# Attention maxima: split on GpSimd and brought into the query stack through DRAM

## What was changed

GpSimd reads `minus_max` itself, as soon as the maxima of a pair of heads are there, and writes the high part (a sum with zeros, rounded to the narrower type) and the low part (the difference) into `max_parts`, which now has the queries on partitions. SyncE stores it to a DRAM tensor, waits for the store, and loads it from there into the rows of `q_stack`, in one load of two rows for each side. The "max" item is gone from TensorE, VectorE and the turns of the PSUM banks. The copy of v moves into the same GpSimd loop.

```diff
-        max_parts = ... [UNITS, 2, PARTS, P], F32R
+        max_parts = ... [P, 2, HPS, QT, PARTS, 2], F32R
...
-                if s == 5 and 0 <= n + 1 < HALVES:
-                    out.append((s, "max", None))
...
# SyncE
-                    sp.wait_ge(item_done, start_of(J, r) + max_item(r) + 1)
+                    sp.wait_ge(max_split, HPS * (n + 2))
+                    sp.dma_start(max_dram[nxt, :, :, :, :].rearrange("h (t q) s i -> q (h t) (s i)", q=P),
+                                 max_parts[:, nxt, :, :, :, :].bitcast(F32).rearrange("q h t s i -> q (h t) (s i)")
+                                 ).then_inc(max_stored, 16)
+                    sp.wait_ge(max_stored, 16 * (n + 2))
                     for side in range(2):
-                        for s in range(PARTS):
-                            row = side * ROW_TILE + ROWS + s
-                            dst = m.q_stack[row:row + 1, (r + 1) % 4, :, :].bitcast(F32)
-                            sp.dma_start(dst.rearrange("o h (t q) -> o (h t) q", q=P),
-                                         max_parts[side * SIDE:(side + 1) * SIDE, nxt, s, :].bitcast(F32)
-                                         ).then_inc(max_loaded[nxt], 16)
+                        row = side * ROW_TILE + ROWS
+                        dst = m.q_stack[row:row + PARTS, (r + 1) % 4, :, :].bitcast(F32)
+                        sp.dma_start(dst.rearrange("s h q -> s (h q)"),
+                                     max_dram[nxt, :, :, :, side].rearrange("h q s -> s (h q)"),
+                                     allow_slow_non_contiguous=True).then_inc(max_loaded[nxt], 16)
...
# GpSimd
+                    for pair in range(HPS):
+                        count = HPS * (n + 1) + pair + 1
+                        pool.wait_ge(item_done, start_of(J, r) + pair * maxima_of_next(r))
...
+                        pool.tensor_tensor(high, new, m.zeros[:, 0:SIDE].rearrange("p (i t) -> p i t", i=2), ALU.add).then_inc(max_high, 1)
+                        pool.wait_ge(max_high, count)
+                        pool.tensor_tensor(low, new, high.bitcast(F32), ALU.subtract).then_inc(max_split, 1)
...
# TensorE
-                    ins = pe.transpose(banks[0:UNITS, 0, 0:P], minus_max[:, half_r % 2, :], m.ident[:, :])
...
# VectorE
+                        if s == KT // 2 and unit < SIDE and not (isinstance(J, int) and n < 0):
+                            dve.wait_ge(max_split, HPS * (n + 1))
...
-                        ge(dve, max_loaded[par], MAX_LOADS * (2 * J + (r + 1) // 2))
-                        row = banks[0:UNITS, 0, 0:P]
-                        chain.then(dve.tensor_copy(max_parts[:, par, 0, :], row))
-                        dve.tensor_tensor(max_parts[:, par, 1, :], row, max_parts[:, par, 0, :].bitcast(F32),
-                                          ALU.subtract).then_inc(item_done, 1)
```

More of the change, by code:

```diff
@@ L152, in __init__ @@
         self.ones = sb("ones_row", [1, P])
+        self.zeros = sb("zeros", [P, HG * HQ // P // 2])
         self.psum = ctx.enter_context(nc.psum_tensor("psum", [P, 8, 512], F32))
@@ L195, in _ @@
             dve.memset(m.ones[:, :], 1.0)
+            dve.memset(m.zeros[:, :], 0.0)
             dve.memset(m.k_stack[32:64, :, :, :].bitcast(F32), 1.0)
@@ L513, in projection, with attention @@
     return {"gpsimd": gpsimd, "vector": vector, "run": run}
-def attention(nc, m, layer, stacks, nxt, loads=None):
+def attention(nc, m, layer, stacks, nxt, max_dram, loads=None):
     shared = layer == 1
@@ L525, in attention @@
     SIDE = UNITS // 2
-    MAX_LOADS = 16 * 2 * PARTS
+    MAX_LOADS = 16 * 2
     HEAD_AT = (1, 3, 0, 2)
@@ L538, in attention @@
         dve_steps = sem("dve_steps_att")
+        max_high, max_split = sem("max_high"), sem("max_split")
+        max_stored = sem("max_stored")
         probs = [m.scratch[:, i * HG * HQ:(i + 1) * HG * HQ].rearrange("p (h q) -> p h q", h=HG)
@@ L544, in attention @@
         minus_max = ctx.enter_context(nc.sbuf_tensor(f"minus_max_{layer}", [P, 2, UNITS], F32))
-        max_parts = ctx.enter_context(nc.sbuf_tensor(f"max_parts_{layer}", [UNITS, 2, PARTS, P], F32R))
+        max_parts = ctx.enter_context(nc.sbuf_tensor(f"max_parts_{layer}", [P, 2, HPS, QT, PARTS, 2], F32R))
         inverse = ctx.enter_context(nc.sbuf_tensor(f"inverse_{layer}", [P, 2, UNITS], F32))
@@ L622, in ring, with out_at, maxima_of_next @@
             return [(s, kind, unit, base + i, (starts[r] + i) % 2) for i, (s, kind, unit) in enumerate(shape)]
-        def out_item(r):
+        def out_at(r):
             return [i for i, it in enumerate(items(r)) if it[1] == "out"][0]
-        def max_item(r):
-            return [i for i, it in enumerate(items(r)) if it[1] == "max"][0]
+        def maxima_of_next(r):
+            return len([it for it in items(r) if it[0] < KT // 2])
         block = ctx.enter_context(nc.Block())
@@ L661, in _, with v_copy @@
         def _(pool):
-            def v_copy(J, r):
-                ge(pool, pv_done, (2 * J + r - 1) * 2 * KT)
+            def v_copy(J, g):
                 if shared:
-                    b = (2 * J + r) // (GROUPS // B)
+                    b = (2 * J + g) // (GROUPS // B)
                     src = m.v[:, bass.ds(b * (GROUPS // B), 1), :, 0:DH].rearrange("p o t (h d) -> p (o t) h d", h=1)
@@ L669, in v_copy, with period, of_pair @@
                 else:
-                    src = m.v[:, bass.ds(2 * J + r, 1), :, :].rearrange("p o t (h d) -> p (o t) h d", h=HG)
-                pool.tensor_copy(m.v_group[:, r % 2, :, :, 0:DH], src).then_inc(v_ready, 1)
+                    src = m.v[:, bass.ds(2 * J + g, 1), :, :].rearrange("p o t (h d) -> p (o t) h d", h=HG)
+                pool.tensor_copy(m.v_group[:, g % 2, :, :, 0:DH], src).then_inc(v_ready, 1)
+            def period(J, r):
+                n = PER * J + r
+                static = isinstance(J, int)
+                if r % 2 == 0 and (not static or (n >= 2 and n // 2 + 1 < GROUPS)):
+                    pool.wait_ge(pv_done, n * KT)
+                    v_copy(J, r // 2 + 1)
+                if not static or 0 <= n + 1 < HALVES:
+                    par = (r + 1) % 2
+                    ge(pool, max_loaded[par], MAX_LOADS * (2 * J + (r + 1) // 2))
+                    for pair in range(HPS):
+                        count = HPS * (n + 1) + pair + 1
+                        pool.wait_ge(item_done, start_of(J, r) + pair * maxima_of_next(r))
+                        def of_pair(ap):
+                            return ap.rearrange("p (i h t) -> p i h t", i=2, h=HPS)[:, :, pair, :]
+                        high, low = (max_parts[:, par, pair, :, i, :].rearrange("p t i -> p i t") for i in range(PARTS))
+                        new = of_pair(minus_max[:, par, :])
+                        pool.tensor_tensor(high, new, m.zeros[:, 0:SIDE].rearrange("p (i t) -> p i t", i=2), ALU.add).then_inc(max_high, 1)
+                        pool.wait_ge(max_high, count)
+                        pool.tensor_tensor(low, new, high.bitcast(F32), ALU.subtract).then_inc(max_split, 1)
             v_copy(0, 0)
             v_copy(0, 1)
-            with pool.Fori(1, GROUPS // 2) as J:
-                v_copy(J, 0)
-                v_copy(J, 1)
+            loop(pool, period)
             nxt["gpsimd"](pool, "early")
@@ L696, in unit_half, with out_item @@
                     ins.then_inc(item_full, 1)
[L698 to L702, removed]
-                    ins = pe.transpose(banks[0:UNITS, 0, 0:P], minus_max[:, half_r % 2, :], m.ident[:, :])
[L705 to L709, removed]
+            def out_item(J, r, index, slot, half_r):
+                ge(pe, item_done, index - 1)
+                pe.wait_ge(zt_ready, PER * J + r)
+                for t in range(QT):
+                    ins = pe.transpose(m.psum[:, S_BANK + 2 * slot, t * P:(t + 1) * P],
+                                       zt[half_r % 2][:, t * P:(t + 1) * P], m.ident[:, :])
                 ins.then_inc(item_full, 1)
@@ L761, in period @@
                     for _, kind, unit, index, slot in here:
-                        if kind == "max":
-                            front = todo[[x[1] for x in todo].index("max") - 1]
-                            item(J, r, kind, index, slot, r + 1, front[0] < KT // 2)
                         if kind == "out":
-                            item(J, r, kind, index, slot, r - 1)
+                            out_item(J, r, index, slot, r - 1)
                     if not shared and r == HALVES - 1 and s == 4:
@@ L785, in take_out @@
                 if not (isinstance(J, int) and n - 3 < 0):
-                    act.wait_ge(item_done, start_of(J, r) - 2 * FULL + out_item(LOOP_FROM) + 1
-                                if not isinstance(J, int) else starts[n - 2] + out_item(n - 2) + 1)
+                    act.wait_ge(item_done, start_of(J, r) - 2 * FULL + out_at(LOOP_FROM) + 1
+                                if not isinstance(J, int) else starts[n - 2] + out_at(n - 2) + 1)
```

(20 more changed lines are left out.)

## The computation

```python
x = x + ln(attention_0(ln(x)))      # 16 heads of 16, q, k and v per head, output matrix
x = x + ln(experts(ln(x)))          # 8 experts of 256 x 256, top 2 of 10 gates
x = x + ln(attention_1(ln(x)))      # 16 query heads of 16, one shared k and v
x = x + ln(spectral(ln(x)))         # FFT over features, a complex matrix, inverse FFT

# inside an attention layer
attn = softmax(einsum('nqhd,nkhd->nqkh', q, k) * scale, over k)
z = einsum('nqkh,nkhd->nqhd', attn, v)
```

## Where the time went without the edit

| | before |
|---|---|
| time, median of three runs | 2158.34 us |
| the profiled execution, its own time | 2179.29 us |
| span of its profile | 2177.3 us |
| TensorE (PE) busy | 2067.2 us, 95% |
| VectorE (DVE) busy | 1656.5 us, 76% |
| ScalarE (ACT) busy | 1305.3 us, 60% |
| GpSimd (POOL) busy | 196.6 us, 9% |
| mean granted TensorE clock | 0.934 |

### Profiler output for the unedited kernel

The page is one execution under the profiler, slowest core; times in us unless marked ns, Lnnn a source line. Parts: engine busy times, 40 slices in busy tenths (PEclk is TensorE's granted clock), DMA queues, the critical chain, the costliest instruction groups (busy, mean ns, idle before and its releaser), DMA issues. The chain is left out here.

```text
span 2177.3 us, 37712 instructions
## 1 busy us (share of the span) xinstructions
PE 2067.2 (95%) x10928; PEld 973.4 (45%) x10928; DVE 1656.5 (76%) x2591; ACT 1305.3 (60%) x2516; POOL 196.6 (9%) x414
## 2 busy tenths in 40 slices
PE   7999999999999999799999889999999999999897
PEld 4543333333333333588888443333333333333254
DVE  5358888888888885478778568888888888789153
ACT  2307777777777777433332217777777777677554
POOL 2100000000000000132232100000000000000055
PEclk9959999999999999999999978999999999999557
DMA  8611111121112110000000241111112111110001
GB/s 282 221 31 30 31 37 30 41 40 31 36 30 50 30 30 1 1 1 0 0 0 1 102 114 31 37 31 37 30 30 51 30 38 30 30 37 16 1 20 58
DMA packets 59402, 91.32 MB, mean 42 GB/s; under 512 B 13353, under 2 KB 28338, under 8 KB 59314
## 3 DMA queue, kind: packets, MB, share of 16 engines
q1 hardware_dynamic: 58354, 89.50, 17.0%
q10 hardware_dynamic: 960, 0.85, 0.1%
HBM read 59.37 MB, written 29.88 MB: 41 GB/s over the span
## 5 line engine op out<-in xcount | busy, mean ns | idle before, releaser
L830 DVE TENSOR_REDUCE minus_max<-psum 128x1 f32<-128x1024 f32 x1024 | 1207.0, 1219 | 183.7 <-PE psum L691 183.5
L803 ACT ACTIVATE scratch<-psum 128x512 f32<-128x512 f32 x2048 | 1067.8, 604 | 417.8 <-PE psum L737 406.5
L737 PE MATMUL psum<-q_stack,k_stack 50*128 50x512 f32 x2048 | 807.0, 475 | 21.8 <-ACT scratch L803 21.2
L691 PE MATMUL psum<-k_stack,q_stack 48*128 48x512 f32 x2048 | 694.3, 451 | 39.5 <-DVE minus_max L830 22.8
L720 PE MATMUL psum<-scratch,v_group 128*32 128x512 f32 x4096 | 566.2, 626 | 4.2
L691 PEld LDWEIGHTS psum<-k_stack,q_stack 48*128 48x128 f32 x2048 | 323.9, 194 | 521.3 <-DVE minus_max L830 416.8
L737 PEld LDWEIGHTS psum<-q_stack,k_stack 50*128 50x128 f32 x2048 | 342.3, 189 | 218.0 <-ACT scratch L803 200.5
L992 PE MATMUL psum<-expert_w_sb,scratch 128*128 128x256 f32 x1024 | 236.2, 382 | 0.1
L992 PEld LDWEIGHTS psum<-expert_w_sb,scratch 128*128 128x128 f32 x1024 | 189.8, 190 | 29.1 <-DVE scratch L1223 3.3
L671 POOL COPY v_group<-v_res 128x512 f32 (+1 forms) x32 | 19.5, 614 | 1403.1 <-PE psum L720 1350.2
L720 PEld LDWEIGHTS psum<-scratch,v_group 128*32 128x32 f32 x4096 | 83.4, 109 | 140.0 <-ACT scratch L803 71.0
(11 more groups left out here) (119 smaller groups left out, 1266.6 us busy)
## 6 DMA issues: line engine op xcount, KB each, us to landing
q_stack<-q_parts SPq DMA_DIRECT2D x384, 64.0 KB, 2.2
k_stack<-k_parts SPq DMA_DIRECT2D x192, 128.0 KB, 4.2
q_parts<-scratch SPq DMA_DIRECT2D x16, 1024.0 KB, 4.2
k_parts<-scratch SPq DMA_DIRECT2D x8, 1024.0 KB, 4.4
x_res<-in_x SPq DMA_DIRECT2D x8, 512.0 KB, 7.0
q_stack<-max_parts SPq DMA_DIRECT2D x256, 4.0 KB
out<-x_res SPq DMA_DIRECT2D x8, 512.0 KB, 2.9
expert_w_sb<-in_expert_w SPq DMA_DIRECT2D x2, 1024.0 KB
```

Source lines behind the costliest of these rows:

```text
L691: ins = pe.matmul(m.psum[:, S_BANK + 2 * slot + kh, :], m.q_stack[rows, half_r % 4, pair, t * P:(t + 1) * P], m.k_stack[rows, half_r // 2 ...
L737: pe.matmul(m.psum[:, ST_BANK + i % ST_BANKS, :], m.k_stack[rows, r // 2 % 2, h // 2, s * P:(s + 1) * P], m.q_stack[rows, r % 4, h // 2, : ...
L803: act.activation(probs[s % P_SLOTS][:, h, :], m.psum[:, ST_BANK + i % ST_BANKS, :], ACT.Exp, scale=SCALE).then_inc(exp_done, 1)
L830: dve.tensor_reduce(minus_max[:, par, unit:unit + 1], banks, AX.XY, ALU.max, negate=True).then_inc(item_done, 1)
```

## Expected

The loads of the maxima rows were to decide: a half grows from 22 to 37.4 us, 15.4 us more in about 62 halves, so 2158 + 955 = 3113 us; predicted 3100 us, 2120 to 4000 us in 8 of 10 cases.

## Timing with the edit

Run time went up by 49.3%.

With the change the kernel takes 3220.35 us, the median of four runs (3208.97 to 3243.85), beside 2158.94 us for the kernel before on the same chip: a ratio of 1.493, 95% interval 1.4836 to 1.5025. It is 1061 us slower; 3100 us was forecast, and a range of 2120 to 4000 us.

What follows compares the result with a forecast made beforehand.

Steps and rivals of the forecast that it cites:

- The path: Attention halves: exponent matmuls wait for the maxima rows, TensorE behind them; some 7 us of 22 left for both loads.
- The sum: Period of one attention half: 11.8 + 0.6 + 2.5 + 22.5 = 37.4 us, 15.4 us more, in about 62 halves.
- The term for the loads: Both loads of the maxima rows in a half: 2048 x 10 ns + 2 us = 22.5 us.
- the first term: Start of a half until its maxima are reduced, 11.8 us, plus about 0.6 us for the split.
- side figure of 2490 us: Kernel time if each four-byte packet of the maxima loads costs 5 ns; at 16 ns near 3880 us.
- The step that failed: Maxima loads: two rows get two DMA engines, 1024 packets each, second load behind the first, 22.5 us for both.
- The 10 ns: Cost of a four-byte packet in the maxima loads, estimated as a third of 33 ns for old packets.
- the prediction's own formula: Time of both maxima loads in a half: 2048 packets times the price of a packet, plus 2 us.
- The strongest way to the other side: Maxima loads spread over all 16 engines, 256 packets each, about 4.6 us, kernel about 2126 us; chance of faster 0.25.
- The gain: Attention steps: removing the maxima's transpose, copy and subtraction gives back 0.5 us a half, 32 us with 64 halves.

## Afterwards

### Why the prediction was right, and where it was not

**The main cause.** The kernel is 1061 us slower because the maxima's rows are loaded in 4096 runs of four bytes a half, written into two neighbouring SBUF partitions at a time, and such writes pass at about 5.2 ns each. The two loads take 21.93 us; TensorE waits for them 15 us in each half, so that a half takes 38.72 us instead of 22.39. With the same store, split, wait and number of loads, but each row read as one stretch of 4 KB (its values are then those of other queries), the kernel took 2124.06 us. With runs of 8 bytes, half as many for the same bytes, it took 2566.12 us.

**The path: right.** The prediction said that the exponent matmuls wait for the maxima and hold up all of TensorE behind them, that the store and the loads stand in a row after the split, and that about 7 us of a half are free for the loads. The trace shows just that chain, and of the 21.93 us of the loads TensorE stood idle for 15.02, which leaves 6.9 us free. GpSimd's four operations of 0.21 us and the store of 2.96 us harm nothing: both stayed in the kernel that took 2124.06 us.

**The sum: right within 4%, in part by luck.** Predicted for a half were 12.4 us to the split, 2.5 us for the store and 22.5 us for the loads, 37.4 us; measured in one half were 13.83, 2.96 and 21.93 us, 38.72 us, and on average over the trace 14.9, 3.1 and 21.6 us, 39.6 us. The term for the loads came out for a reason that is not the predicted one (next paragraph). The 1.4 us missing in the first term of this half is the clock: after the wait TensorE's first step took 4.06 us at a granted clock of 0.50, where it took 2.61 us before. Nothing in the forecast allowed for it. It is about 90 us of the loss in 64 halves, and more where the clock stays low longer, as after 275.33 us, where this part took 16.43 us. The forecast's side figure of 2490 us for 5 ns a packet comes out at 2477 us by its own terms.

**The step that failed: why a load takes 22 us.** The prediction had it that a load of two rows gets only two DMA engines, that an engine takes 10 ns a packet, and that sixteen engines would bring the kernel to 2126 us. The first holds: the packets of the trace count out to two semaphore writes a load with an outer dimension of 2, as they do to 8 for the loads of before with 8 runs, and to 16 for those cut into an outer dimension of 16. But the conclusion is false. With the same four-byte runs spread over sixteen engines the kernel took 3315.88 us, and the loads 21.05 us. The 10 ns were a third of a figure for 512-byte packets, an estimate without a row behind it. They looked right by luck: two engines that share 5.2 ns a run take 10.4 ns each. With the two rows of a load far apart, the same two engines made 1360 packets in 4 us, 5.9 ns each; with this pace the prediction's own formula, 2048 packets and 2 us, gives 14.1 us, and 14.42 us were measured there. The strongest way to the other side, as the prediction named it, would not have led there.

**What stands in its place.** What sets the time of the loads is where the words are written. The same 4096 four-byte reads into 128 partitions were complete 4.9 us after the first issue, and that kernel took 2134.22 us. Read from places 1 KB apart in another tensor but written into single rows of the same four partitions, the kernel took 3262.79 us, and the loads 21.69 us. And with each of the two loads filling partitions 48 and 112, then 49 and 113, in place of 48 and 49, then 112 and 113, the loads fell from 21.93 to 14.42 us and the kernel to 2783.77 us. Distant rows are thus faster than neighbouring ones with the same two engines; through what, no run shows. The 5.9 ns a packet of one engine with distant rows cannot be what held the changed kernel's loads: a price inside each engine would fall with sixteen of them, and the loads took 21.05 us there.

**The gain: right in kind, undersized.** Removing the item from TensorE and VectorE was to give 0.5 us a half, 32 us in all. With whole rows loaded a half took 21.74 us, 0.65 us less than 22.39 us, 42 us in all, and the kernel's time was 0.9797 of the one before (0.971 to 0.9883). The forecast compared the step with the item, 3.18 us, with the one behind it, 2.68 us, but that one was held up by the item too: without the item both took 2.61 us, 0.64 us less together.

**What stays open.** Which partitions hold each other up was tried with two pairs of neighbours (48 and 49, 112 and 113) and two of distant rows (48 and 112, 49 and 113). The kernel with sixteen engines had single-row loads to partitions 48, 49, 112 and 113 issued within 2.74 us and was no faster, although distant rows helped when two engines wrote both at once (14.42 us); why is not shown. Nor is it shown why the first packets to neighbouring rows still pass at 340 in a microsecond and the later ones at 164 to 190.

### What to carry to other kernels

Before a DMA goes on a path that an engine waits for, count its contiguous runs on both sides, and count how many SBUF partitions they are written to: here 4096 runs of four bytes took 22 us into two neighbouring partitions at a time and 4.9 us into 128, while 16 KB in whole rows fitted into some 7 us of slack. More engines did not help while all runs of a load ended in one row: 21.05 us on sixteen, 21.93 on two. The way out is a layout in which the load finds longer runs, as in the kernel before, whose loads of the maxima had runs of 512 bytes after a transpose on TensorE; a correct kernel that brings whole rows through DRAM was not tried here. And look for the hidden second term when TensorE starts to wait: here its granted clock fell to 0.50, and the first step after a wait took 4.06 us instead of 2.61.

### What the runs showed that was not expected

- Four-byte writes into one row, or into two neighbouring rows, pass at nearly the same pace from two DMA engines and from sixteen (21.93 and 21.05 us for 4096), and from narrow or wide places in DRAM (21.05 and 21.69 us).
- With the rows of a load far apart one DMA engine made a four-byte packet in 5.9 ns (two of them 1360 in 4 us); with neighbouring rows both together made 164 to 190 in a microsecond after the first ones.
- The busy share of the DMA engines can be above 1 in a stretch (3.33 here, with 16 engines writing into single rows): packets of one engine overlap in time. So a high share is no sign that the engines are the limit: the same reads into 128 partitions were complete in 4.9 us.
- Other transfers of the queue take longer beside such a load. With sixteen engines writing into single rows the 64 KB loads of q landed after 17.0 us instead of 2.3; being asked for some halves ahead, they made TensorE wait nowhere in the trace.
